# Maxima products of a piece in one group from 64 rows per head, with a new plan of PSUM banks

## The diff under test

All four maxima products of a piece (2 heads x 2 tiles of 128 queries) run as one group behind the values of a step, for piece n + 5, and take the 64 rounded rows of each head. The first pair lies in banks 5 and 6, the second in 3 and 4. The scores' ring has four banks, 1 to 4; keys use bank 0, values 5, queries 6, sums and outputs 1, alphas and maxima rows 2. New waits follow from it: the value projection waits for the reduction of the first pair, the third block of scores for that of the second. The query tiles of a pair are written straight from PSUM (two by VectorE, two by ScalarE) in place of a copy by ScalarE and four by VectorE. The scale 1/8 moves into the layer norm's square root.

```diff
-    SRING, PRING, QRING = 3, 8, 3
+    SRING, PRING, QRING = 4, 8, 3
...
-        bank_S = [ps[:, 2 + i, :] for i in range(SRING)]
-        bank_M, bank_M1 = ps[:, 5:7, :], ps[:, 3:5, :]
-        maxima_banks = lambda g, qt: bank_M1 if g < PPC and qt else bank_M
-        MAXIMA_BANKS = (5, 6)
+        bank_S = [ps[:, 1 + i, :] for i in range(SRING)]
+        maxima_banks = (ps[:, 5:7, :], ps[:, 3:5, :])
...
+        BANKS = {"k": 0, "v": 5, "l": 1, "a": 2, "y": 1, "m": 2, "q": 6}
+        LATE_BANKS = (0, 5, 6)
...
             def project_v(h):
...
                 dst = begin("v", h)
+                if h >= PPC:
+
+                    pe.wait_ge(max_ok, 2 * h + 1)
...
             def maxima(g, qt):
...
-                wait(pe, max_ok, 2 * g + qt - (1 if 0 < g < PPC or (g, qt) == (0, 1) else 0))
+                if g:
+                    pe.wait_ge(max_ok, 2 * g + qt - 1)
+                if g == PPC and qt == 1:
+                    pe.wait_ge(*freed("v", PPC - 1))
+                if g > PPC and qt == 0:
+                    pe.wait_ge(*freed("v", g - 1))
+                    if g - LEAD in query_at:
+                        pe.wait_ge(*freed("q", query_at[g - LEAD]))
+                if g > PPC and qt == 1:
+                    pe.wait_ge(exp_ok, NB * (g - PPC))
                 for h in range(2):
-                    part = heads[h] if g < PPC else slice(0, P)
-                    last = mm(maxima_banks(g, qt)[:, h, :], q1[part, slot_q(j), h, qt * P:(qt + 1) * P], ks[part, g % KRING, h, :],
-                              start=True, stop=True)
+                    last = mm(maxima_banks[qt][:, h, :], q1[heads[h], slot_q(j), h, qt * P:(qt + 1) * P],
+                              ks[heads[h], g % KRING, h, :], start=True, stop=True)
...
             def scores(b):
...
-                if b < SRING:
-
-                    pe.wait_ge(w_free[2 + b], bank_no.count(2 + b))
+                if g == 0 or k < 2:
+                    wait(pe, w_free[1 + k], bank_no[:scored_from[g]].count(1 + k))
+                if k == 2 and g + PPC < N:
+                    pe.wait_ge(max_ok, 2 * (g + PPC) + 2)
...
-                if n > 0 and g - 1 < N:
-                    maxima(g - 1, 0)
...
                 for key in vals:
                     visit(*key)
-                if 0 < n and g - 1 < N:
-                    maxima(g - 1, 1)
                 for b in blocks[2:]:
                     scores(b)
-                if n == 0:
-                    maxima(g - 1, 1)
                 for b in blocks:
                     values(b)
-                for key in tiled + whole:
+                for key in tiled:
+                    visit(*key)
+                if g < N:
+                    maxima(g, 0)
+                    maxima(g, 1)
+                for key in whole:
                     visit(*key)
...
+            def q_tiles(j):
+
+                act.wait_ge(q_ok, q_base(j) + 4)
+                for h in range(2):
+                    act.activation(q1[heads[1 - h], slot_q(j), h, :], bank_of("q", j)[heads[h], 0:S], ACT.Identity,
+                                   bias=bqT[heads[h], j:j + 1]).then_inc(free_of("q", j) if h else q_ok, 1)
...
             def q_split(j):
...
-                dve.wait_ge(*freed("q", j))
+                dve.wait_ge(*filled("q", j))
                 for h in range(2):
-                    for half in range(2):
-                        dve.tensor_copy(q1[heads[half], at, h, :], q_raw[heads[h], :]).then_inc(q_ok, 1)
-                q_second(j)
+                    dve.tensor_scalar(q1[heads[h], at, h, :], src[heads[h], 0:S], bqT[heads[h], j:j + 1], None, ALU.add)\
+                        .then_inc(q_ok, 1)
+                for h in range(2):
+                    dve.wait_ge(q_ok, q_base(j) + h + 1)
+                    dve.scalar_tensor_tensor(q2[0:HD, at, h, :], src[heads[h], 0:S], bqT[heads[h], j:j + 1],
+                                             q1[heads[h], at, h, :].bitcast(F32), ALU.add, ALU.subtract).then_inc(q_ok, 1)
...
-                if 0 <= g - 1 < N:
+                if PPC < g - 1 < N:
                     maximum(g - 1, 0)
-                for key in keys:
-                    visit(*key)
-                if 0 <= g - 1 < N:
                     maximum(g - 1, 1)
                     if g % PPC == 0:
                         unit_max(g // PPC - 1)
+                for key in keys:
+                    visit(*key)
+                if n in query_at:
+                    q_split(query_at[n])
```

More of the change, by code:

```diff
@@ L100, in perceiver_core @@
         ones = tile("ones", [P, HD])
-        eps = tile("eps", [P, 1])
+        eps = tile("eps", [P, 2])
         bT = tile("bT", [P, 3 * PAIRS])
@@ L250, in perceiver_core @@
         unit_of_piece = lambda g: g // PPC
+        q_base = lambda j: 6 * j if j <= 2 else 12 + 5 * (j - 2)
         last_k = (N - PPC * 2 - 1, N - 1)
@@ L282, in round_ops @@
             return [(c, op) for op in ROUND_AT.get(n % ROUND_EVERY, ())] if 0 <= c < NW else []
+        query_at = {PPC * first_unit(j) - 6 - 2 * (j % 2): j for j in range(2, PAIRS)}
         WEIGHT_VISITS = {N - 4: [("kvT", 0)], N - 3: [("wc", 0)]}
@@ L304, in visits_of @@
                     whole.append(("y2", PAIRS - 1))
-            for j in range(1, PAIRS):
-                if j > 1 and n == PPC * first_unit(j) - 6 - 2 * (j % 2):
-                    whole.append(("q", j))
+            if n in query_at:
+                vals.insert(0, ("q", query_at[n]))
             whole += WEIGHT_VISITS.get(n, [])
@@ L313, in perceiver_core @@
                  ("q", 1): 7, ("k", 3): 1, ("v", 2): 2, ("k", 4): 7, ("m", 0): 2, ("v", 3): 4}
-        visits = list(START)
+        BANKS = {"k": 0, "v": 5, "l": 1, "a": 2, "y": 1, "m": 2, "q": 6}
+        LATE_BANKS = (0, 5, 6)
+        visits, scored_from = list(START), {}
         for n in STEPS:
-            for group in visits_of(n):
-                visits += group
+            keys, vals, tiled, whole = visits_of(n)
+            visits += keys
+            scored_from[n] = len(visits)
+            visits += vals + tiled + whole
         TAIL = {"x2T0": 0, "x2T1": 1, "lat": 6, "q2": 5, "kr0": 0, "kr1": 1, "vr": 6, "rT": 0, "x1": 1, "x3T": 0, "hT": 1,
@@ L326, in perceiver_core @@
         bank_no = [START[visits[i]] if i < early else
-                   ((0, 1) + MAXIMA_BANKS)[(i - late) % 4] if late <= i < tail else
-                   TAIL[visits[i][1]] if i >= tail else (i - early) % 2 for i in range(len(visits))]
+                   LATE_BANKS[(i - late) % 3] if late <= i < tail else
+                   TAIL[visits[i][1]] if i >= tail else BANKS[visits[i][0]] for i in range(len(visits))]
         turn_no = [bank_no[:i].count(no) for i, no in enumerate(bank_no)]
@@ L485, in _ @@
             pool.memset(ident[:, :], 0.0).then_inc(const, 1)
-            pool.memset(eps[:, :], EPS).then_inc(const, 1)
+            pool.memset(eps[:, 0:1], EPS).then_inc(const, 1)
+            pool.memset(eps[:, 1:2], EPS / SCALE ** 2).then_inc(const, 1)
             pool.memset(ones[:, :], 1.0).then_inc(const, 1)
-            pool.wait_ge(const, 3)
+            pool.wait_ge(const, 4)
             pool.affine_select(out=ident[:, :], in_=ident[:, :], compare_op=ALU.not_equal, fill=1.0, base=0,
@@ L571, in begin @@
             def begin(*key):
-                if bank_no[index[key]] in MAXIMA_BANKS and turn_no[index[key]] == 0:
+                if index[key] >= late and bank_no[index[key]] in (5, 6):
                     pe.wait_ge(max_ok, 2 * N)
@@ L636, in project_q @@
                     pe.wait_ge(*freed("x", 0))
+                if j >= 2:
+                    pe.wait_ge(max_ok, 2 * (PPC * first_unit(j) - 6 - 2 * (j % 2) + PPC) + 1)
                 three(dst[:, 0:S], lambda a, b, kt: (wq_s[:, a, kt, j % 2 * P:(j % 2 + 1) * P], xnT[:, b, kt, :]))\
@@ L644, in maxima @@
                 if qt == 0:
[L645 to L649, removed]
-                wait(pe, max_ok, 2 * g + qt - (1 if 0 < g < PPC or (g, qt) == (0, 1) else 0))
+                    pe.wait_ge(khi_ok, 2 * (g + 1))
+                    pe.wait_ge(q_ok, q_base(j) + 2)
+                if g:
[8 more added lines that the diff above has]
+                    pe.wait_ge(exp_ok, NB * (g - PPC))
                 for h in range(2):
-                    part = heads[h] if g < PPC else slice(0, P)
-                    last = mm(maxima_banks(g, qt)[:, h, :], q1[part, slot_q(j), h, qt * P:(qt + 1) * P], ks[part, g % KRING, h, :],
-                              start=True, stop=True)
+                    last = mm(maxima_banks[qt][:, h, :], q1[heads[h], slot_q(j), h, qt * P:(qt + 1) * P],
+                              ks[heads[h], g % KRING, h, :], start=True, stop=True)
                 last.then_inc(m_ps, 1)
@@ L669, in scores @@
                     pe.wait_ge(*freed("m", u))
-                    pe.wait_ge(q_ok, 6 * (pair_of(u) + 1))
+                    pe.wait_ge(q_ok, q_base(pair_of(u) + 1))
+                    if pair_of(u) >= 2:
```

(56 more changed lines are left out.)

## What the kernel has to compute

```python
q = (scale * (Q @ Wq + bq)).reshape(bs, q_len, NH, DM)     # Q = layernorm(x), 256 rows, scale = 1/8
k = (K @ Wk + bk).reshape(bs, kv_len, NH, DM)              # K = V = context, 4096 rows
v = (V @ Wv + bv).reshape(bs, kv_len, NH, DM)
qk = jnp.einsum('nlhd,nshd->nhls', q, k)
a = jax.nn.softmax(qk, axis=-1)
o = jnp.einsum('nhls,nshd->nlhd', a, v).reshape(bs, q_len, NH * DM)
return o @ Wo + bo
```

## The kernel as it stood

| what | value |
|---|---|
| time, median of 3 runs | 592.8 us (592.34 to 592.81) |
| profiled execution: its time, its span | 593.15 us, 591.3 us |
| spans of the 8 cores | 588.6 to 591.3 us |
| granted TensorE clock, mean over the span | 0.997 to 1.0 on all cores |
| TensorE (PE) busy | 571.6 us, 97% of the span |
| VectorE (DVE) busy | 437.5 us, 74% |
| ScalarE (ACT) busy | 387.7 us, 66% |
| GpSimd (POOL) busy | 345.4 us, 58% |
| chain that ended last | PE 82%, DVE 13%, issue 2%, ACT 1%, DMA 1% |

### Its profile

One profiled execution on the slowest core, in us unless ns is written; L12 is line 12 of the kernel. 1 busy time (PEld: TensorE's weight loads), 2 busy tenths in 40 slices (PEclk: granted clock), 3 DMA queues, 4 the chain that ended last, 5 costly groups with the idle time before them and its releaser, 6 DMA issues.

```text
span 591.3 us, 10667 instructions; the slowest of 8 cores (588.6 to 591.3 us)
## 1 busy us (share of the span) xinstructions
PE 571.6 (97%) x4031; PEld 465.7 (79%) x4031; DVE 437.5 (74%) x561; ACT 387.7 (66%) x690; POOL 345.4 (58%) x272
## 2 busy tenths in 40 slices
PE   7899999999999999999999999999999999999887
PEld 6668888788788887878788887878888888877675
DVE  3987977779869767779969777789967556538563
ACT  4797677676577667676567667667566766675351
POOL 2657777665666577665666677675566556684000
PEclk9999999999999999999999999999999999999999
DMA  7530001100020201000020202000010600010000
GB/s 195 162 102 16 2 1 34 17 1 0 10 50 2 63 2 36 14 2 1 11 48 0 64 2 50 1 0 2 10 26 1 188 6 0 1 50 2 1 1 4
DMA packets 29954, 17.40 MB, mean 29 GB/s; under 512 B 19064, under 2 KB 27088, under 8 KB 29904
## 3 DMA queue, kind: packets, MB, share of 16 engines
q1 hardware_dynamic: 29504, 16.42, 10.8%
q10 hardware_dynamic: 400, 0.31, 0.3%
HBM read 14.50 MB, written 2.23 MB: 28 GB/s over the span
## 4 chain that ended last, share of the span: by engine, by line
PE 82%; DVE 13%; issue 2%; ACT 1%; DMA 1%; DVEq 0%
PE ps L584 27%; PE ps L700 19%; PE ps L653 10%; PE ps L683 9%; PE ps L684 9%; DVE negmp L1252 3%; DVE q L1236 2%; PE ps L716 1%; PE ps L741 1%; DMA y<-x_rows 1%; DVE l L1306 1%; DVE q L1245 1%; PE ps L590 1%; DVE o L1352 1%; PE ps L661 1%
## 5 line engine op out<-in xcount | busy, mean ns | idle before, releaser
L548 POOL TENSOR_TENSOR acc<-acc,prob 128x512 f32<-128x512 f32 x216 | 289.2, 1339 | 139.3 <-ACT prob L1031 116.8
L1252 DVE TENSOR_REDUCE negmp<-ps 128x2 f32<-128x1024 f32 x128 | 156.1, 1222 | 43.0 <-PE ps L653 41.8
L981 ACT ACTIVATE ks<-ps,bT 64x512 fp32r<-64x512 f32 x128 | 87.6, 684 | 111.4 <-PE ps L584 109.7
L1031 ACT ACTIVATE prob<-ps 128x512 f32<-128x512 f32 x256 | 138.7, 596 | 28.3 <-PE ps L684 26.1
L683 PE MATMUL ps<-q,ks 128*128 128x256 f32 x512 | 128.6, 283 | 0.8 <-DVE q L1267 0.8
L684 PE MATMUL ps<-q,k 68*128 68x256 f32 x512 | 128.4, 283 | 0.0
L700 PE MATMUL ps<-prob,v 128*64 128x256 f32 x1024 | 124.8, 386 | 0.1
L1225 DVE SCALAR_TENSOR_TENSOR ks<-ps,bT,ks 64x512 fp32r<-64x512 f32 x128 | 96.0, 750 | 29.3 <-ACT ks L981 27.5
L683 PEld LDWEIGHTS ps<-q,ks 128*128 128x128 f32 x512 | 97.2, 190 | 6.0 <-DVE q L1267 1.0
L684 PEld LDWEIGHTS ps<-q,k 68*128 68x128 f32 x512 | 97.5, 190 | 5.4
L700 PEld LDWEIGHTS ps<-prob,v 128*64 128x64 f32 x1024 | 67.9, 136 | 36.8 <-ACT prob L1031 0.7
(11 more groups left out here) (193 smaller groups left out, 492.5 us busy)
## 6 DMA issues: line engine op xcount, KB each, us to landing
v<-ctx_T SPq DMA_DIRECT2D x6, 512.0 KB, 10.7
wq_raw<-L_xattn_Wq SPq DMA_DIRECT2D x4, 256.0 KB, 4.2
wv_raw<-L_xattn_Wv SPq DMA_DIRECT2D x4, 256.0 KB, 4.0
ff_w<-ctx_T SPq DMA_DIRECT2D x2, 512.0 KB, 12.1
wo<-L_xattn_Wo SPq DMA_DIRECT2D x8, 128.0 KB, 2.1
wk_raw<-L_xattn_Wk SPq DMA_DIRECT2D x3, 256.0 KB, 3.6
gate_rounded<-ff_w SPq DMA_DIRECT2D x22, 32.0 KB, 1.7
up_rounded<-ff_w SPq DMA_DIRECT2D x22, 32.0 KB, 1.8
```

Source lines behind the costliest of these rows:

```text
L548: pool.tensor_tensor(acc[:, u % 2, :], before, prob[:, b % PRING, :], ALU.add).then_inc(acc_ok, 1)
L981: act.activation(ks[heads[h], g % KRING, h, :], bank_of("k", g)[heads[h], :], ACT.Identity, bias=bkT[heads[h], j:j + 1]).then_inc(khi_ok, 1)
L1031: act.activation(prob[:, b % PRING, :], bank_S[b % SRING], ACT.Exp).then_inc(exp_ok, 1)
L1252: dve.tensor_reduce(negmp[:, slot_q(pair_of(u)), :, qt, at], maxima_banks(g, qt), AX.X, ALU.max, negate=True)\
```

## Forecast, written ahead of the run

The prediction took TensorE, busy 97% of the span, to bound the kernel. From 592.8 us it took 16 us for cheaper maxima products and added 4 us for new waits, giving 581 us, range 573 to 589.

## Measured

Change in run time: +1.5%.

The changed kernel takes 600.98 us (median of 4 runs, 600.68 to 602.28) against 592.63 us before: a ratio of 1.0146, 95% interval 1.0128 to 1.0163. It is slower by 8.4 us, where 581 us were forecast. All times told here are of undisturbed runs: one run of the last experiment, at 637.57 us with one die at a granted clock of 0.85 to 0.90, is left out.

The account below looks back on a forecast made before the run.

Parts of the forecast that it names:

- TensorE as the bound: Main loop: TensorE, busy 97% of the span, sets the time, so work it drops comes off the end.
- the gain of 16 us: Main loop: one group of maxima products instead of two saves 0.27 us a step, 16 us over sixty of 64 pieces.
- The overlap of two heads: Maxima products: four on 64 rows in one group take 0.67 us, as in the opening, because the heads overlap.
- 4 us for the new waits: Unit ends: TensorE waits for late reductions, 0.8 us at each of some 15 steps at worst, 4 us likely.
- The other side: Main loop: VectorE late in most steps, 0.35 us lost against 0.27 us gained, 598 us; chance of slower 0.09.
- The queries: Query tiles written from PSUM take work from ScalarE and VectorE, neither at the limit: no effect on the time.

Follow-up runs that it names:

- the last experiment: The changed kernel with the low part of piece 2's keys one place earlier on VectorE in the opening: 599.20 to 603.23 us, ratio 1.0118 to the kernel before.

## Review

### Why the prediction was wrong

**The main cause.** The changed kernel is slower because the value projection now needs, in the same step, a reduction of maxima that VectorE does only behind its unit-end work. TensorE's waits in the main loop of 64 steps rose from 4.0 to 19.9 us, 15.9 us, more than the 14.2 us by which its work there fell. With nothing but the alphas moved behind the two reductions the kernel took 587.85 us instead of 600.98 us, faster than before the change; with the reciprocals and the pairs' outputs moved as well it took 584.33 us, near the 581 us that had been forecast.

**TensorE as the bound, and the gain of 16 us.** It was forecast that each of 60 steps would lose about 0.27 us of products. A step without waits went from 7.77 to 7.49 us, and the loop without its waits and its half clock from 498.6 to 484.4 us: 14.2 us. This step held, and nearly in size.

**The overlap of two heads.** The forecast read from the opening that four products on 64 rows take 0.67 us, and they took 0.66 us in the loop. Two in a group do not gain: with the products on 64 rows left in two groups of two, the kernel took 603.13 us, 9.4 us above the 593.72 us of the kernel before in the same runs. Between the value projection and the scores such a group pays 0.09 us in front and 0.10 us behind and is itself only 0.05 us shorter. The Trainium skill's "TensorEngine Tiling (Array Packing)", section "Tiling Modes", says that a change of the tiling mode drains TensorE; these two edges agree with it.

**The step that failed: 4 us for the new waits.** The forecast named the right mechanism, VectorE late at a unit's end. It put it at 0.8 us in each of some 15 steps at worst, which is 12 us, and at 4 us in the likely case, without a working for the 4 us. TensorE's waits in the loop rose by 15.9 us, more than the worst case. The mis-sized term is the work ahead of the reduction. Where 0.68 us for the row of maxima was taken from a line, the alphas had no line: they are 0.87 us, 0.27 us of waiting for ScalarE and 1.09 us, so the wait was 1.87 to 1.94 us at the longest ones, and moving the alphas took about 10 us of waits out of the loop. The output of a pair, a step or two behind a unit's end, cost up to another 1.4 us. All of it had been in the trace before (the alphas with 1.07, 0.27 and 1.11 us), where the reduction was needed only half a step later, which hid it.

**What the forecast left out.** The new banks also put the first scores into a bank that held a projection of keys: TensorE stood 2.4 us for it, and the opening grew from 25.0 to 29.2 us. With VectorE's work on these keys one place earlier the wait was 0.9 us and the opening 26.6 us. In the loop the second block of scores stood three times for the bank of the alphas; these 2.2 us are part of the waits above. And the longest waits were followed by stretches at half clock (a granted clock of 1.2 instead of 2.4 GHz): two of 3.4 us in the loop of the slowest core, 1.7 us each. Of the slowest cores' spans 12 us less were forecast and 7.8 us more measured. The difference of 19.8 us is 11.9 us of waits beyond the 4 us, 4.2 us in the opening, 3.4 us of half clock in the loop, 1.8 us of gain that is missing and 1.6 us at the end, less 3.1 us ahead of the first product of the maxima.

**The other side.** The forecast gave 598 us if VectorE came late in most steps. The time was near that, but not by that way: most steps show no wait at all (7.49 us each where nothing else is done), and 20 of the 64 steps, at a unit's end and up to two behind it, carry the waits.

**The queries.** Nothing was forecast for writing them straight from PSUM. The 1.2 us that TensorE stood in front of each of three query projections were the alphas again: with the alphas moved, no wait above 0.15 us was left there, and twice the next products of the maxima stood 0.16 us for a query tile. No larger loss of the queries' own was found.

### What to carry to other kernels

A saving on the bounding engine arrives in full only if no buffer's release gets a nearer deadline: when two uses of a bank move closer together, list what the releasing engine has ahead of that release in each kind of step, above all the rare ones, with a duration for each item. If the release is late, move the other work behind it before giving the plan up: that turned 1.5% slower into 1.6% faster here. Products on half the rows pay for edges, so they belong in one group, as large as the banks allow.

### What the runs showed of the hardware

A difference of 128 x 4 elements on VectorE took 0.87 us at the unit's end and 0.15 us two places later. In the slow case GpSimd had a row of additions under way, one of which ended at 102.12 us, just where the difference ended (101.27 + 0.87); in the fast case it had none under way. The same holds of all eight differences of the kernel after on the core read: they took 0.82 to 1.01 us, and each ended within 0.02 us of the end of an addition. With the alphas moved seven of eight met no addition and took 0.15 us, and the one that met one took 0.86 us. The Trainium skill's "SBUF — State Buffer", section "SBUF: two separate sides", describes a port pair that VectorE's instructions with two SBUF inputs share with GpSimd, as a lock for a whole instruction; these ends agree with that, but no run here took GpSimd's work away.

The granted clock fell from 2.4 to 1.2 GHz behind idle waits of TensorE of 1.87 to 1.94 us in an otherwise full loop, and behind one of 2.4 us in the opening, and not on every core: cores 4 and 7 of the kernel after ran the same program with 20.0 and 19.9 us of waits in the loop, at mean clocks of 0.997 and 0.989, and took 595.6 and 599.1 us. With the wait in the opening cut from 2.4 to 0.9 us the clock fell behind it on none of 8 cores, instead of 7.
